# Head 0's masks and the exponentials' table moved into the projection, the value bias's products with Wout moved four heads back: one block of attention and experts, one core

## The chip, the core and the metric

The kernel runs on one core of a Trainium2 chip. The metric is the device time of one execution in microseconds; several executions are timed and their median is taken. One more execution is recorded by the hardware profiler, and all rows below come from it.

## The reference

For x of shape (8, 512, 256): every token is normalised (mean and variance over its 256 values), and to x are added an attention and a mixture of experts, both computed from the normalised tokens.

```python
xn = _layernorm(x)
# attention: 16 heads of 16 columns, a band of 64 tokens to either side
q, k, v = split(xn @ Wqkv + bqkv)          # per head
scores = q @ k.T * 16 ** -0.5
scores = where(abs(i - j) <= 64, scores, lowest)
att = (softmax(scores) @ v) @ Wout + bout
# experts: the two best of 8 by xn @ router_w + router_b, softmax over the two
h = relu(xn @ w1[e] + b1[e]); y = h @ w2[e] + b2[e]
out = x + att + sum(gate * y)
```

All matrices are float32. The kernel reaches float32's precision by splitting an operand into a rounded part ("hi") and a residue ("lo") and adding three products.

## The kernel before, in words

Three functions are written one behind the other for the five engines, each engine with its own list of instructions and semaphores between them; no barrier stands between the functions, so an engine goes on into the next function as soon as its own list and its waits allow.

`norm_project` loops over the 8 batches of 512 tokens. For every batch it normalises, transposes the tokens, and computes q and k in four blocks of 128 rows (m = 0 to 3), the values in four token tiles, and the router's logits beside the values. A block of q or k is finished by ScalarE, which adds the bias and rounds (L455), and by VectorE, which takes the residue (L392); two tiles of values at a time are rounded by ScalarE (L460) and their residue taken by VectorE (L400). VectorE's last work of a batch is the logits (L405, L409). SyncE stores the normalised rows (L210) and q and k (L235), and loads a stack of four heads of q and k at a time (L86, L89).

`attend` loops over batches b and heads n = 0 to 15; batch 0 and the last one are written out, those between are a loop on the chip. The work of one head passes through four engines:

1. TensorE computes the scores inside the band (L1171 to L1175).
2. VectorE adds the mask and takes the row minimum of the negated scores, in four pieces (L875); two pieces make a half.
3. ScalarE takes the exponentials in four pieces (L1091), which also gives the sums.
4. TensorE transposes the weights in seven pieces, four and three (L1185).
5. ScalarE rounds them out of PSUM in two parts (L1104), VectorE takes the residues (L886).
6. TensorE multiplies them with the head's values (L1201), which GpSimd has spread into place (L821, L822).

The order is written out by hand. For head n TensorE's list has: transposes of n, scores of n + 3, weighted values of n - 1. ScalarE's has: rounding of n, second half of the exponentials of n + 1, first half of those of n + 2. VectorE's has, for both halves: residue of n, masks of n + 3. Ahead of the loop TensorE computes the scores of heads 0, 1 and 2, VectorE masks heads 0, 1 and 2, and ScalarE takes the exponentials of head 0 and the first half of head 1's.

Batch 0 carries further work between the heads: the router's top two on VectorE (`find_top`, at heads 3, 4, 5, 6, 11 and 12), and a constant for the output. The values are used without their bias; since the weights of a row add up to one, the bias's product with Wout is a constant row, which is added to bout once. For that SyncE loads Wout, bout and the values' bias (L665 to L667), TensorE multiplies (L1274, at head 1), ScalarE rounds Wout (L1129, at head 2), and VectorE takes Wout's residue and adds the constant (L1041, L1044, at head 3). GpSimd reads the sum at head 14.

The table of ScalarE's functions is loaded by an instruction that the compiler puts ahead of an activation that needs another table than the active one.

`experts` then runs 39 steps of 256 rows each.

## Time and profile before

| | us |
|---|---|
| median of 3 timed runs | 938.47 |
| lowest and highest | 937.49, 938.86 |
| the profiled execution's own time | 936.41 |
| its span, from the first to the last instruction | 934.7 |
| mean granted TensorE clock | 0.994 |

The span is what the rows below lie in; times in them count from its start. The projection takes the first 92 us, attention the time to about 480, the experts the rest.

### The profile page before, as it was taken

Reading aid. Unit: us, or ns where it says so; the run is one execution under the profiler, and the core shown is the slowest. Engines: PE = TensorE matmul, PEld = TensorE weight load, DVE = VectorE, ACT = ScalarE, POOL = GpSimd, SP = SyncE. Lnnn points to the kernel's source line nnn. Section 1 sums busy time; section 2 is a strip of 40 time slices with the busy share of each in tenths; the row PEclk is TensorE's granted clock in tenths of the full one; section 3 lists DMA queues with packets and bytes.
Section 4 is the critical chain, followed back from the end, with each engine's and each line's share of the span. In section 5 each row is a group of like instructions: output and inputs, shape, how many; then the busy total and the mean of one; then the engine's idle time right before and its main releaser. Section 6 shows DMA issues by size and latency. Waiting matters only on the chain.

```text
span 934.7 us, 27577 instructions
## 1 busy us (share of the span) xinstructions
PE 896.4 (96%) x7684; PEld 870.2 (93%) x7684; DVE 826.1 (88%) x2173; ACT 739.4 (79%) x1983; POOL 492.4 (53%) x700
## 2 busy tenths in 40 slices
PE   5999799999999999999999999999999999999996
PEld 4888689889999999999989999999999999999996
DVE  6886899998888888888878999999999999999995
ACT  3555899889999999999977777777777777777773
POOL 5220123145555555555555666656666665666663
PEclk9999999999999999999999999999999999999999
DMA  4989523434444444444335222222212222222210
GB/s 138 337 312 305 166 70 115 128 95 137 140 134 137 137 134 139 134 136 147 107 94 163 44 37 45 42 41 37 34 30 50 47 45 45 36 45 36 39 20 1
DMA packets 69884, 95.34 MB, mean 102 GB/s; under 512 B 15565, under 2 KB 48976, under 8 KB 69712
## 3 DMA queue, kind: packets, MB, share of 16 engines
q1 hardware_dynamic: 52816, 77.97, 27.0%
q0 software_dynamic: 17024, 16.88, 11.2%
q8 instruction: 17, 0.28, 0.1%
q14 instruction: 27, 0.22, 0.1%
HBM read 62.91 MB, written 35.53 MB: 105 GB/s over the span
## 4 chain that ended last, share of the span: by engine, by line
PE 72%; DVE 12%; issue 5%; ACT 5%; SPq 3%; DMA 1%; POOL 1%; DVEq 0%; ACTq 0%; POOLq 0%
PE ps_experts L1597 23%; PE ps_experts L1581 22%; PE ps_attend L1201 9%; PE ps_attend L1185 6%; DVE weights_qkv L875 4%; DVE work L886 3%; PE ps_project L508 3%; ACT weights_qkv L1091 3%; PE ps_attend L1171 3%; PE ps_attend L1233 2%; ACT work L1104 2%; SPq L235 1%; PE ps_project L486 1%; PE ps_experts L1568 1%; PE ps_attend L1210 1%
## 5 line engine op out<-in xcount | busy, mean ns | idle before, releaser
L1091 ACT ACTIVATE weights_qkv<-weights_qkv,low 128x256 f32<-128x256 f32 (+1 forms) x512 | 240.2, 480 | 1.0 <-DVE low L875 1.0
L1523 ACT ACTIVATE hid<-ps_experts,b_s 128x256 f32<-128x256 f32 x312 | 131.0, 473 | 113.1 <-PE ps_experts L1581 82.2
L1581 PE MATMUL ps_experts<-work,q_st 128*128 128x256 f32 x1872 | 219.0, 276 | 0.1
L1581 PEld LDWEIGHTS ps_experts<-work,q_st 128*128 128x128 f32 x1872 | 215.3, 188 | 0.3 <-issue 0.3
L1419 POOL DMA_INDIRECT out<-y,target x78 | 137.4, 1761 | 110.9 <-DVE y L1490 95.6
L886 DVE TENSOR_TENSOR work<-ps_attend,work 128x512 fp32r<-128x512 f32 (+1 forms) x256 | 158.4, 620 | 38.9 <-ACT work L1104 38.4
L1201 PE MATMUL ps_attend<-work,v_m 128*80 128x256 f32 (+7 forms) x1536 | 186.4, 270 | 2.2 <-DVE inv_t L899 1.7
L1597 PE MATMUL ps_experts<-v_m,work 128*128 128x256 f32 x624 | 175.4, 281 | 1.2 <-DVE split L1465 1.1
L1201 PEld LDWEIGHTS ps_attend<-work,v_m 128*80 128x80 f32 (+3 forms) x1536 | 169.9, 161 | 3.9 <-issue 3.9
L1597 PE MATMUL ps_experts<-k_st,work 128*128 128x256 f32 x624 | 172.6, 277 | 0.0
L1597 PE MATMUL ps_experts<-v_m,split 128*128 128x256 f32 x624 | 172.4, 276 | 0.0
L875 DVE CUSTOM_DVE_ANT_0 weights_qkv<-ps_attend,band 128x256 f32<-128x256 f32 x384 | 150.1, 416 | 4.1 <-PE ps_attend L1175 2.3
L1104 ACT ACTIVATE work<-ps_attend 128x512 fp32r<-128x512 f32 (+1 forms) x256 | 127.3, 544 | 17.5 <-PE ps_attend L1185 16.0
L1185 PE MATMUL ps_attend<-ident,weights_qkv 128*128 128x128 f32 x896 | 129.0, 279 | 11.4 <-DVE work L886 7.6
L1185 PEld LDWEIGHTS ps_attend<-ident,weights_qkv 128*128 128x128 f32 x896 | 98.1, 141 | 23.4 <-DVE work L886 12.3
L1597 PEld LDWEIGHTS ps_experts<-v_m,work 128*128 128x128 f32 x624 | 117.1, 188 | 1.5 <-issue 1.3
L1597 PEld LDWEIGHTS ps_experts<-v_m,split 128*128 128x128 f32 x624 | 117.2, 188 | 0.0
L1597 PEld LDWEIGHTS ps_experts<-k_st,work 128*128 128x128 f32 x624 | 117.1, 188 | 0.0
L821 POOL MEMSET v_m<- 128x128 f32 x128 | 26.5, 207 | 170.5 <-PE ps_attend L1201 152.9
L1465 DVE TENSOR_TENSOR split<-hid,work 128x512 fp32r<-128x512 f32 x156 | 108.0, 692 | 5.3
L1091 ACT ACTIVATION_READ_ACCUMULATOR weights_qkv<-weights_qkv,low 128x1 f32 x512 | 101.5, 198 | 0.0
L1463 DVE CAST work<-hid 128x512 fp32r<-128x512 f32 x156 | 75.9, 486 | 23.3 <-ACT hid L1523 20.0
(181 smaller groups left out, 1695.5 us busy)
## 6 DMA issues: line engine op xcount, KB each, us to landing
weights_qkv<-in_w SPq DMA_DIRECT2D x15, 1024.0 KB, 5.7
qk_hi<-weights_qkv SPq DMA_DIRECT2D x16, 512.0 KB, 5.5
qk_lo<-weights_qkv SPq DMA_DIRECT2D x16, 512.0 KB, 6.1
q_st<-qk_hi SPq DMA_DIRECT2D x128, 64.0 KB
k_st<-qk_hi SPq DMA_DIRECT2D x128, 64.0 KB
xn_rows<-weights_qkv SPq DMA_DIRECT2D x8, 512.0 KB, 5.2
k_st<-qk_lo SPq DMA_DIRECT2D x64, 64.0 KB
q_st<-qk_lo SPq DMA_DIRECT2D x64, 64.0 KB
```

Source lines behind the costliest of these rows:

```text
L875: ins = v.tensor_tensor_reduce(out=wt[:, ring, cols], in0=ps[:, bank, cols.start % 512:(cols.stop - 1) % 512 + 1], in1=edge[:] if i == TB ...
L886: v.tensor_tensor(lo[:, f:l], ps[:, bank_t[h], 0:l - f], hi[:, f:l].bitcast(F32), ALU.subtract).then_inc(s_plo, 1)
L1091: ins = act.activation(wt[:, ring, at_tile(i)], wt[:, ring, at_tile(i)], ACT.Exp, bias=low[:, ring, i:i + 1], scale=-1.0, accum_out=total[ ...
L1104: act.activation(pt[:, k % 2, 0, f:l], ps[:, bank_t[h], 0:l - f], ACT.Copy).then_inc(s_phi, 1)
L1185: ins = pe.transpose(ps[:, bank_t[n // TB], n % TB * P:(n % TB + 1) * P], wt[:, ring, f:f + P], g.ident[:])
L1201: ins = pe.matmul(ps[0:rows, bank_o, o:o + z - a], v_m[:, ring, vv, t, 0:rows], w[:, a:z], start=(j == 0 and t == 0 and p == 0), stop=(j = ...
L1419: pool.indirect_dma_start(out_tokens, bass.IndirectOffsetOnAxis(ap=target[:, h:h + 1], axis=0), y[:, h], None, bounds_check=T - 1, oob_is_ ...
L1463: v.tensor_copy(h_hi[:, 2 * n:2 * n + 2], hid[:, n % 2]).then_inc(s_hhi, 1)
L1465: v.tensor_tensor(h_lo[:, 2 * n:2 * n + 2], hid[:, n % 2], h_hi[:, 2 * n:2 * n + 2].bitcast(F32), ALU.subtract).then_inc(s_h, 1)
L1523: ins = act.activation(hid[:, n % 2, j], ps[:, bank_h[n], j * ROWS:(j + 1) * ROWS], ACT.Relu, bias=b1[:, ds(e * FC + 2 * n + j, 1)])
L1581: ins = pe.matmul(ps[:, bank_h[m // 2], m % 2 * ROWS:(m % 2 + 1) * ROWS], w[:, c, m * P:(m + 1) * P], xx[:, c, :], start=(k == 0), stop=(k ...
L1597: ins = pe.matmul(ps[:, bank_y[h], 0:D], a[:, m, h * P:(h + 1) * P], w[:, m, :], start=(m == 0 and k == 0), stop=(m == FC - 1 and k == 2))
```

## The change

It moves four things and adds one small activation.

- In the last batch of the projection VectorE masks head 0's scores between the residue of the last block of k (m = 3) and the residue of the last two tiles of values. It waits there for the mask's constants, for the stores of all normalised rows, and for head 0's scores. The masks of heads 1 and 2 stay at the head of attention.
- ScalarE, in the last batch of the projection, behind the copy of the first two tiles of values (m = 2), takes one exponential of a column of 128 values into a tile `warm` that nothing reads. The table of the exponentials is thereby needed there.
- The products of the values' bias with Wout go from head 1 to head 5 of batch 0, the rounding of Wout from head 2 to head 5, its residue and the constant's sum from head 3 to head 6.
- The mask becomes a function of its own (`mask_scores`), and the PSUM and the masked weights get one name for all three functions; the instructions themselves stay as they are.

```diff
--- before.py
+++ after.py
@@ -91,6 +91,20 @@
                          ).then_inc(g.s_stack[ring], 16)
 
 
+def at_tile(i):
+    return slice(2 * P * i, 2 * P * i + (P if i == TB - 1 else 2 * P))
+
+
+def mask_scores(v, g, ps, k, ring, half):
+    for i in (2 * half, 2 * half + 1):
+        cols = at_tile(i)
+        ins = v.tensor_tensor_reduce(
+            out=g.wt[:, ring, cols], in0=ps[:, 2 * (k % 2) + i // 2, cols.start % 512:(cols.stop - 1) % 512 + 1],
+            in1=g.edge[:] if i == TB - 1 else g.band[:], scale=1.0, scalar=FAR, op0=ALU.add, op1=ALU.min,
+            accum_out=g.low[:, ring, i:i + 1])
+    return ins
+
+
 def norm_project(nc, g):
 
 
...
@@ -130,6 +144,7 @@
         xt_hi = g.split
         xt_lo = g.work[:, 0:2 * DC * N].rearrange("p (r c n) -> p r c n", r=2, c=DC)
         lg = sb("lg", [P, TB, E])
+        warm = sb("warm", [P, 1])
 
         s_wqkv = sem("s_wqkv", "sp")
         s_w = sem("s_w", "sp")
@@ -394,6 +409,12 @@
                                                op0=ALU.add, op1=ALU.subtract).then_inc(s_qklo, 1)
                         if m == 1 and more(b, 2):
                             statistics(b + 2, par)
+                        if m == 2 * DC - 1 and not more(b, 1):
+                            v.wait_ge(s_const, 5 + START)
+                            v.wait_ge(s_xnout, 16 * B + START)
+                            v.wait_ge(g.later["s_s"], 1 + START)
+                            for half in range(2):
+                                mask_scores(v, g, ps, 0, 0, half).then_inc(g.later["s_low"], 1)
                         if m >= DC:
                             n = m - DC
                             v.wait_ge(s_vhi, 2 * b + n + 1 + START)
@@ -460,6 +481,8 @@
                             act.activation(g.v_of(b, 0, 2 * n).bitcast(F32R), v_tiles(n), ACT.Copy).then_inc(s_vhi, 1)
                         if m == DC and more(b, 2):
                             variance_root(b + 2)
+                        if m == DC and not more(b, 1):
+                            act.activation(warm[:], b_s[:, 0:1], ACT.Exp)
 
                 each_batch(act, batch)
 
...
@@ -869,15 +889,7 @@
                         if not fresh:
                             v.wait_ge(s_t, 2 * (m - WT + 1) + START)
                             v.sem_inc(g.tick, 1)
-                    for i in (2 * half, 2 * half + 1):
-                        cols = at_tile(i)
-                        bank = bank_s[k % 2][i // 2]
-                        ins = v.tensor_tensor_reduce(
-                            out=wt[:, ring, cols], in0=ps[:, bank, cols.start % 512:(cols.stop - 1) % 512 + 1],
-                            in1=edge[:] if i == TB - 1 else band[:], scale=1.0, scalar=FAR, op0=ALU.add, op1=ALU.min,
-                            accum_out=low[:, ring, i:i + 1])
-                        if i % 2:
-                            ins.then_inc(s_low, 1)
+                    mask_scores(v, g, ps, k, ring, half).then_inc(s_low, 1)
 
                 def lo_of_weights(b, k, h):
                     m, (hi, lo) = heads * b + k, (pt[:, k % 2, 0], pt[:, k % 2, 1])
@@ -1004,9 +1016,7 @@
                     v.wait_ge(s_rank, 19 + START)
                     v.tensor_scalar(g.step_expert[:], expert_f[:], float(E - 1), None, ALU.min).then_inc(s_named, 1)
 
-                v.wait_ge(g.projection["s_const"], 5 + START)
-                v.wait_ge(g.projection["s_xnout"], 16 * B + START)
-                for k in range(WT - 1):
+                for k in range(1, WT - 1):
                     for half in range(2):
                         mask(0, k, half, True)
 
@@ -1036,7 +1046,7 @@
                             lo_of_weights(b, n, half)
                             if not (last and n + 3 >= heads):
                                 mask(b, n + 3, half, first and n == 0)
-                        if first and n == 3:
+                        if first and n == 6:
                             v.wait_ge(s_wohi, 1 + START)
                             v.tensor_tensor(wo_lo[:], wo_raw, wo_hi[:].bitcast(F32), ALU.subtract
                                             ).then_inc(s_wolo, 1)
@@ -1124,7 +1134,7 @@
                         if first and n == 13:
                             act.wait_ge(s_gap, 1 + START)
                             act.activation(ratio[:], ratio[:], ACT.Exp).then_inc(s_ratio, 1)
-                        if first and n == 2:
+                        if first and n == 5:
                             act.wait_ge(s_in, 48 + START)
                             act.activation(wo_hi[:], wo_raw, ACT.Copy).then_inc(s_wohi, 1)
                         if not (last and n + 2 >= heads):
@@ -1268,7 +1278,7 @@
                                 pe.sem_inc(g.tick, 1)
                             at = (0, 3, 6, 8, 10, 12)
                             project(b - 1, n // HC, range(at[n % HC - 1], at[n % HC]))
-                        if first and n == 1:
+                        if first and n == 5:
                             pe.wait_ge(s_in, 48 + START)
                             for c in range(DC):
                                 ins = pe.matmul(ps[:, bank_m, 0:D], b_v[:, c:c + 1].to_broadcast([P, P]),
...
```

## Rows read from the trace of the kernel before

**Rows 1.** Page, busy time of the engines over the span, instructions.

```profile
PE 896.4 (96%) x7684; PEld 870.2 (93%) x7684; DVE 826.1 (88%) x2173; ACT 739.4 (79%) x1983; POOL 492.4 (53%) x700
```

**Rows 2.** Chain of waits, 60 to 112 us: start, length, what.

```profile
97.65 6.17 DMA b_v<-in_bqkv
...
107.37 0.52 ACT wo_hi L1129
```

**Rows 3.** Timeline of ScalarE: start, length, line, operation, tiles, [idle before, releaser].

```profile
51.98 0.20 ACT L421 ACTIVATE root<-var 128x4 f32<-128x4 f32 x1
...
89.19 0.60 ACT L460 ACTIVATE weights_qkv<-ps_project 128x512 fp32r<-128x512 f32 x1
90.57 0.69 ACT L455 ACTIVATE weights_qkv<-ps_project,b_qk_scaled 128x512 fp32r<-128x512 f32 x1 [0.79 <-PE ps_project L508]
92.05 0.60 ACT L460 ACTIVATE weights_qkv<-ps_project 128x512 fp32r<-128x512 f32 x1 [0.78 <-PE ps_project L486]
92.66 1.28 ACT L1091 ACT_TABLE_LOAD   x1
94.90 0.51 ACT L1091 ACTIVATE weights_qkv<-weights_qkv,low 128x256 f32<-128x256 f32 x1 [0.96 <-DVE low L875]
...
96.78 0.49 ACT L1091 ACTIVATE weights_qkv<-weights_qkv,low 128x256 f32<-128x256 f32 x1
...
97.89 1.14 ACT L1104 ACTIVATE work<-ps_attend 128x512 fp32r<-128x512 f32 x2
...
105.53 0.98 ACT L1104 ACTIVATE work<-ps_attend 128x512 fp32r<-128x512 f32 x2 [1.71 <-PE ps_attend L1185]
```

**Rows 4.** Timeline of VectorE at the seam, same columns.

```profile
91.30 0.75 DVE L392 SCALAR_TENSOR_TENSOR weights_qkv<-ps_project,b_qk_scaled,weights_qkv 128x512 fp32r<-128x512 f32 x1 [0.77 <-ACT weights_qkv L455]
92.68 0.69 DVE L400 TENSOR_TENSOR weights_qkv<-ps_project,weights_qkv 128x512 fp32r<-128x512 f32 x1 [0.63 <-ACT weights_qkv L460]
93.28 0.18 DVE L405 TENSOR_TENSOR lg<-ps_project,rb 128x32 f32<-128x32 f32 x1
93.50 0.19 DVE L409 TENSOR_TENSOR weights_qkv<-ps_project,lg 128x32 f32<-128x32 f32 x1
94.09 0.42 DVE L875 CUSTOM_DVE_ANT_0 weights_qkv<-ps_attend,band 128x256 f32<-128x256 f32 x1 [0.40 <-DVE weights_qkv L409]
...
95.34 0.42 DVE L875 CUSTOM_DVE_ANT_0 weights_qkv<-ps_attend,band 128x256 f32<-128x256 f32 x1
...
106.16 0.69 DVE L886 TENSOR_TENSOR work<-ps_attend,work 128x512 fp32r<-128x512 f32 x1 [2.14 <-ACT work L1104]
```

**Rows 5.** Timeline of TensorE at the seam, same columns.

```profile
92.26 0.23 PE L1175 MATMUL ps_attend<-k_st,q_st 128*80 128x128 f32 x1
...
95.48 0.62 PE L1171 MATMUL ps_attend<-k_st,q_st 128*128 128x256 f32 x3 [2.45 <-DVE low L875]
...
97.02 1.47 PE L1185 MATMUL ps_attend<-ident,weights_qkv 128*128 128x128 f32 x7 [0.79 <-ACT weights_qkv L1091]
...
103.86 1.13 PE L1274 MATMUL ps_attend<-weights_qkv,b_v 128*128 128x256 f32 x4 [0.78 <-DMA b_v<-in_bqkv]
104.83 0.93 PE L1185 MATMUL ps_attend<-ident,weights_qkv 128*128 128x128 f32 x7
```

**Rows 6.** Line 210, stores of the normalised rows: issues, landing.

```profile
L210 SPq DMA_DIRECT2D xn_rows<-weights_qkv x8: 395/424/1004, 10.9 to 85.6; - x8
...
DMA to landing us min/median/max: 4.4/5.2/7.0
```

**Rows 7.** Busy us by engine in heads 2 to 7, granted clock, DMA.

```profile
106.16:124.14 17.98, 15.76 (x137) 14.13 (x136) 17.76 (x68) 16.41 (x59) 2.81 (x11) 1.00 0.23 62
```

**Rows 8.** Timelines of TensorE and VectorE at head 6.

```profile
117.48 0.63 PE L1185 MATMUL ps_attend<-ident,weights_qkv 128*128 128x128 f32 x4
...
119.75 0.68 DVE L886 TENSOR_TENSOR work<-ps_attend,work 128x512 fp32r<-128x512 f32 x1
```

**Rows 9.** Busy us by engine and granted clock, 98 to 100 us.

```profile
98.00:100.00 2.00, 1.43 (x9) 1.24 (x7) 1.29 (x4) 1.96 (x7) 0.00 (x0) 0.50 0.97 305
```

More of the change, by code:

```diff
@@ L109, in sem @@
             return by[engine][-1]
-        ps = ctx.enter_context(nc.psum_tensor("ps_project", [P, 8, 512], F32))
+        ps = g.ps
         w_raw = sb("w_raw", [P, DC, 3 * D])
@@ L550, in attend @@
         WT = 4
-        ps = ctx.enter_context(nc.psum_tensor("ps_attend", [P, 8, 512], F32))
+        ps = g.ps
         wo_hi = sb("wo_hi", [P, DC, D], F32R)
@@ L577, in attend @@
         spare = g.spare
-        wt = g.pool[:, spare:spare + WT * SPAN].rearrange("p (r w) -> p r w", r=WT)
+        wt = g.wt
         wo_raw = g.pool[:, spare + WT * SPAN:spare + WT * SPAN + DC * D].rearrange("p (c d) -> p c d", c=DC)
@@ L651, in half_of @@
             return slice(2 * P * h, 2 * P * (h + 1))
-        def at_tile(i):
-            return slice(W * i, W * i + (P if i == TB - 1 else W))
         def each_batch(eng, batch):
@@ L1315, in dma_sem @@
             return ctx.enter_context(nc.semaphore(name))
-        ps = ctx.enter_context(nc.psum_tensor("ps_experts", [P, 8, 512], F32))
+        ps = g.ps
         w1_hi, w1_lo, w2_hi, w2_lo = g.w1_hi, g.w1_lo, g.w2_hi, g.w2_lo
@@ L1619, in build @@
         start = g.spare - B * per_batch
+        g.wt = g.pool[:, g.spare:g.spare + 4 * 7 * P].rearrange("p (r w) -> p r w", r=4)
         g.ident = sb("ident", [P, P])
@@ L1681, in build @@
         g.lo_rows = g.lo_dram.rearrange("b w (a h r) c n -> b w c h r a n", h=2, r=DH)
+        g.ps = ctx.enter_context(nc.psum_tensor("ps", [P, 8, 512], F32))
         g.q_st = sb("q_st", [P, 4 * GP * QW + HALF], F32R)
```

## The prediction

> **What bounds the kernel now.** The page's head [rows 1] says that TensorE is busy 96% of the span; for most of the kernel it is the bound. That is a mean, and the change works only on the seam between projection and attention and on the first heads of batch 0, so I went on to the chain of waits there [rows 2]. The reader is to see that it doesn't run through TensorE's work at this place: the load of the values' bias, issued last on SyncE's queue, takes 6.17 us, and head 2 stands behind the matmuls that wait for it. The timelines by engine say what that costs. ScalarE stands still for 1.71 us ahead of head 2's rounding (L1104) and VectorE for 2.14 us ahead of the subtraction behind it [rows 3, 4], while TensorE shows only 0.78 us of idle time and then 0.97 us of the products, up to head 2's transposes at 104.83 [rows 5]. Before that ScalarE hardly pauses from its first exponential on; what is late is its start, 94.90, though head 0's scores end at 92.26 + 0.23 = 92.49 [rows 3, 5]. So there are two places to gain: the start of head 0 and the wait for the bias.
>
> Below, M0 is the start of head 0's masks and M1 that of head 1's (94.09 and 95.34 now); times are of the profiled execution.
>
> **The table load and the small exponential.** Now the load takes 1.28 us at 92.66, right behind the last copy of the values, and the first exponential comes at 94.90 after 0.96 us of waiting for VectorE [rows 3]: as things are the load costs nothing. The change puts it behind the copy that ends at 89.19 + 0.60 = 89.79, into an idle stretch of 0.79 us. 89.79 + 1.28 = 91.07. A small activation is 0.20 long [rows 3], and the next one starts before its end: neighbours overlap by some 0.09 (92.68 + 0.69 against 93.28 [rows 4]), so I count 0.11. The last bias addition (L455) then starts at about 91.19 instead of 90.57, 0.62 late; of the 1.39 us the idle stretch covers the rest. What is late next: the residue L392 on VectorE, 91.92 instead of 91.30; behind it head 1's scores (they wait for that residue, and are wanted only at M1) and SyncE's last two stores of q and k, by about 0.1 (its queue was full until then). The last copy of the values isn't moved: its matmuls end at about 92.0 anyway.
>
> Unknown is whether a load costs its neighbours more than its own 1.28 us. From below: the copy before it ends at 92.65 and the load starts at 92.66, nothing between. From above: the exponential started 2.24 us after the load did, just when VectorE released it. I take 1.28, since the idle time there has a releaser of its own; 0.96 more stays for the range.
>
> The Trainium skill, ScalarE: Activation LUTs, section "What ACT_TABLE_LOAD costs", speaks against the move: 1283 ns and a drain of about 1380 ns, 2.66 us for every switch of set. The trace has the 1283 ns, but its first exponential, 2.24 us after the load began, leaves no room for all of that drain behind it. By the page M0 and all that hangs on it would be 1.38 us later than in my sum.
>
> **Head 0's masks ahead of the last values.** They add three waits on VectorE. The masks' constants are long made. The stores of the normalised rows took at most 7.0 us to land and the last is issued at 85.6 [rows 6], so 92.6 at the latest. Head 0's scores end at 92.49. The residue (L392) ends at 91.92 + 0.75 - 0.09 = 92.58. These come together, and with some hundredths for the waits M0 is about 92.65 instead of 94.09.
>
> Queued behind the masks are the last values' residue (L400) and the logits (L405, L409). The masks take 95.34 - 94.09 = 1.25; the rest, by the rows' own spacing, 93.50 - 92.68 = 0.82 and 94.09 - 93.50 = 0.59 [rows 4]. M1 is 92.65 + 1.25 + 0.82 + 0.59 = 95.31, against 95.34: **head 1's masks don't move**. VectorE gains the 0.63 us for which it stood ahead of L400, and the late L392 takes it away again. The values' residue is 1.2 us late; GpSimd copies them behind it for head 0's weighted values, which come 7 us later. The logits end at about 94.9, and TensorE waits for them ahead of its first transposes, which the exponentials release at 95.6. Both are covered, the second by 0.7 us; without that cover the transposes would be late by what is missing.
>
> With head 0's masks 1.44 us earlier its exponentials start at 93.46 and its transposes at 95.58 instead of 97.02. But ScalarE's order puts half of head 1's exponentials ahead of head 0's rounding, and those wait for M1: 95.31 + 0.81 (as 94.90 stands to 94.09) = 96.12 instead of 96.78. The rounding follows 1.11 later, at 97.23 instead of 97.89 [rows 3]. So the start is worth **0.66 us**, not 1.44. VectorE ends the masks of heads 1 and 2 at 95.31 + 2.50 = 97.81, about when the first rounded half is there, so it follows without loss.
>
> **The bias's products four heads later.** From 97.23 on ScalarE has work back to back until (105.53 - 1.71) - 0.66 = 103.16. TensorE ends head 0's weighted values at (103.86 - 0.78) - 0.66 = 102.42 and can go on at once with head 2's transposes, whose first half takes 105.53 - 104.83 = 0.70: 103.12. So head 2's rounding starts at 103.16 instead of 105.53, and the whole **1.71 us** of ScalarE's idle time are gone. Together 0.66 + 1.71 = 2.37.
>
> At head 5 the products cost 0.97 us of TensorE and the rounding of Wout 0.52 us of ScalarE [rows 2]; its residue and the bias's sum leave head 3 of VectorE's list and come back, the same length, at head 6. Nothing is saved in work. What bounds there is VectorE, which also has the router's top two: busy 17.76 of 17.98 us, ScalarE 16.41, TensorE 15.76 [rows 7]. ScalarE's 0.52 fit into its 1.57 us of free time. TensorE's 0.97 are covered so: head 6's transposes would start at 117.48 + 0.97 = 118.45 in the old timing, half of them take 0.63 and their rounding half of 1.14, so 119.65, and VectorE's subtraction isn't due before 119.75, as a step of the router stands ahead of it [rows 3, 8]. With that cover gone, up to 0.97 + 0.52 = 1.49 us would come back. I take nothing.
>
> Issues of SyncE and GpSimd don't change in number or order; the loads of the third stack now follow directly on the bias's issue at 97.65, and the head that wants them comes over 10 us later. Everything behind head 7 should be a pure shift.
>
> **The rivals.**
> First, **the load costs more**, up to 2.24 us, or a further load follows because the bias addition's function has to be brought back. For it: all its lateness goes straight into M0. Against it: the wait for VectorE in [rows 3]. At 2.24 the gain is 2.37 - 0.96 = 1.41, 937.1; with a second load of 1.28 it is 1.09, 937.4. By the skill's figure it would be 0.99, 937.5. If a load also stays where it was, nothing more is lost: it would end before 94, and head 0's exponentials still end before head 1's are released.
>
> Second, **the moved work isn't hidden** at heads 5 and 6. For it: TensorE goes from head 4's weighted values to head 6's transposes without idle time, and I find only 0.1 us of room behind it. The gain is then 2.37 - 1.49 = 0.88, 937.6 at worst.
>
> Third, on the other side, **TensorE's clock**. After TensorE stood for 2.45 and 0.79 us [rows 5] the granted clock is at 0.50, 1.2 of 2.4 GHz [rows 9], and seven transposes last 1.47 us that last 0.93 later on. In the new order TensorE still has gaps (by my times 93.4 to 94.0, 94.7 to 95.6, 97.4 to 99.3), and the low stretch can lie elsewhere. In six heads TensorE is busy for 15.76 us [rows 7], 2.6 a head at full clock, about half of it weighted values, and 5.2 at half. If the low stretch covers head 0's weighted values, they take 1.3 longer and the gain falls to about 1.1, 937.4. From one whole head at the low level beyond those of now the gain is used up, and with two (2 x 2.6) the kernel is 2.8 slower, 941.3. For it: nothing in the change keeps TensorE busier than now. Against it: the clock is back at 1.00 behind the bias's wait [rows 7], and two of the gaps get shorter.
>
> **How the numbers follow.** The profiled execution took 936.41 us, 1.71 more than its span, and lies 2.06 under the median of the timed runs; the sum is a shift, so 936.41 becomes 934.04 and the median 938.47 - 2.37 = **936.1**. Chances: this forecast 0.63, dearer load 0.13, moved work not hidden 0.10, clock with a smaller gain 0.09, clock and slower 0.05. Upward the range goes to 938.0, over the prices of the first two rivals and the milder clock with some of the timed runs' own spread (1.37 from end to end); downward to 935.2, by the 0.22 us that VectorE stands in [rows 7] and half of that spread. 0.2% is 1.9 us, about what a measurement of this kernel can tell from no change, and the forecast lies only 0.5 beyond it: faster by more 0.60 (nearly all of the forecast's share), within it 0.34, slower 0.06.
>
> **What would show it.** Right: one load at about 89.8 and none later; L455 near 91.2; M0 near 92.65 and M1 still near 95.3; first transposes near 95.6; head 0's rounding near 97.2; no wait for the bias's load anywhere; head 2's rounding near 103.2; VectorE without idle time from there to head 7; the products behind head 4's weighted values with no new gap on VectorE. Wrong: M1 later than 95.6, a granted clock of 0.5 beyond 101, VectorE waiting at head 6, or a later stage that gives the shift back.

## The result, and the profile after

The changed kernel takes 935.48 us in the median of 22 runs (932.82 to 938.59), the kernel before 937.68 in as many runs beside it, so the medians lie 2.2 us apart. The ratio of the runs is 0.9972, with a 95% interval of 0.9962 to 0.9982; that is 2.6 us less (1.7 to 3.6). The forecast was 2.4 less and 936.1. It started from three runs of the kernel before whose median is 0.8 us above that of the 22; from 937.68 its 2.37 would have led to 935.3.

The profiled execution took 934.85 us, 1.56 less than that of before. How the gain arises looks different in the trace than forecast, and the four views below say where. First, the timeline of ScalarE at the seam (start, length, line, operation, tiles, idle before and releaser); the lines of the code have moved by some: L476 was L455, L481 L460, L1101 L1091, L1114 L1104.

```profile
87.91 0.60 ACT L481 ACTIVATE weights_qkv<-ps 128x512 fp32r<-128x512 f32 x1
88.53 1.28 ACT L485 ACT_TABLE_LOAD   x1
89.83 0.20 ACT L485 ACTIVATE warm<-b_qk_scaled 128x1 f32<-128x1 f32 x1
89.94 0.67 ACT L476 ACTIVATE weights_qkv<-ps,b_qk_scaled 128x512 fp32r<-128x512 f32 x1
90.77 0.60 ACT L481 ACTIVATE weights_qkv<-ps 128x512 fp32r<-128x512 f32 x1 [0.16 <-PE ps L509]
92.22 0.51 ACT L1101 ACTIVATE weights_qkv<-weights_qkv,low 128x256 f32<-128x256 f32 x1 [0.85 <-DVE low L101]
...
95.77 0.95 ACT L1114 ACTIVATE work<-ps 128x512 fp32r<-128x512 f32 x2
...
98.47 0.96 ACT L1114 ACTIVATE work<-ps 128x512 fp32r<-128x512 f32 x2
...
102.77 0.98 ACT L1114 ACTIVATE work<-ps 128x512 fp32r<-128x512 f32 x2 [1.48 <-PE ps L1195]
```

One load stands behind the copy of the first values and none later. The small exponential starts 0.02 us after its end, and the last bias addition 0.11 behind that; it has no idle time before it and the copy of the last values 0.16, where both stood for 0.78 us and more in [rows 3]. Head 0's exponentials begin at 92.22, its rounding at 95.77. But ahead of head 2's rounding ScalarE still stands for 1.48 us, and the releaser is TensorE. The timelines of VectorE and of TensorE:

```profile
90.64 0.75 DVE L407 SCALAR_TENSOR_TENSOR weights_qkv<-ps,b_qk_scaled,weights_qkv 128x512 fp32r<-128x512 f32 x1 [1.39 <-ACT weights_qkv L476]
91.41 0.42 DVE L101 CUSTOM_DVE_ANT_0 weights_qkv<-ps,band 128x256 f32<-128x256 f32 x1
...
92.66 0.69 DVE L421 TENSOR_TENSOR weights_qkv<-ps,weights_qkv 128x512 fp32r<-128x512 f32 x1
...
93.95 0.42 DVE L101 CUSTOM_DVE_ANT_0 weights_qkv<-ps,band 128x256 f32<-128x256 f32 x1 [0.29 <-DVE weights_qkv L430]
...
103.41 0.69 DVE L898 TENSOR_TENSOR work<-ps,work 128x512 fp32r<-128x512 f32 x1 [1.92 <-ACT work L1114]
```

```profile
90.57 0.52 PE L1181 MATMUL ps<-k_st,q_st 128*128 128x256 f32 x3
...
92.80 0.62 PE L1181 MATMUL ps<-k_st,q_st 128*128 128x256 f32 x3 [0.60 <-DVE low L101]
...
94.33 0.95 PE L1195 MATMUL ps<-ident,weights_qkv 128*128 128x128 f32 x7 [0.79 <-ACT weights_qkv L1101]
...
97.65 1.25 PE L1195 MATMUL ps<-ident,weights_qkv 128*128 128x128 f32 x7 [1.55 <-ACT weights_qkv L1101]
...
99.22 2.60 PE L1211 MATMUL ps<-work,v_m 128*128 128x192 f32 x12
101.62 1.42 PE L1195 MATMUL ps<-ident,weights_qkv 128*128 128x128 f32 x7
```

No bias is waited for behind head 0's weighted values (99.22), but they last 2.60 us. The windows of the same stretch (busy us by engine, granted TensorE clock, DMA share, GB/s) say why:

```profile
98.00:99.00 1.00, 0.96 (x9) 0.72 (x8) 0.84 (x5) 1.00 (x5) 0.00 (x0) 1.00 1.02 322
99.00:100.00 1.00, 1.00 (x9) 1.00 (x8) 0.91 (x2) 1.00 (x5) 0.00 (x0) 0.61 0.94 201
100.00:101.00 1.00, 1.00 (x7) 1.00 (x6) 1.00 (x6) 1.00 (x5) 0.00 (x0) 0.50 1.01 203
101.00:102.00 1.00, 1.00 (x7) 1.00 (x6) 0.48 (x4) 0.29 (x2) 0.02 (x1) 0.50 0.75 152
...
103.00:104.00 1.00, 1.00 (x12) 1.00 (x11) 0.59 (x1) 1.00 (x3) 0.00 (x0) 1.00 0.62 142
```

The granted clock is at 0.50, 1.2 of 2.4 GHz, just while the weighted values run, after TensorE had stood for 0.60, 0.79 and 1.55 us. In the trace of before the low stretch lay ahead of them [rows 9] and ended before the bias's wait did.

The whole timeline of the changed trace lies earlier already before the seam: head 0's scores start at 90.57 instead of 91.84. The projection's code ahead of them is the same; in the trace of before the granted clock is at 0.50 from 19 to 22 us, and in this one it is 1.00 there. So that places can be compared across traces I count from the start of head 0's scores, called S below. S isn't a matter of the change: in the three of all thirteen traces that have a low stretch near 20 us, two of them of changed kernels, it is 91.84 to 91.88, and in the others 90.34 to 90.57. In that count head 0's rounding moved from 6.05 to 5.20, head 2's from 13.69 to 12.20, head 10's from 38.66 (130.50) to 36.98 (127.55): the first heads are 1.7 us shorter, not 2.4. Then batch 1 gives 1.4 us back, at another low stretch:

```profile
169.00:171.00 2.00, 2.00 (x14) 2.00 (x12) 1.26 (x6) 0.63 (x4) 0.90 (x3) 0.53 0.28 92
```

### The profile page after: what moved, and what is told of

Its sections match the earlier page's. It is cut to its first block, busy times and chain, and to the rows that moved or that the text cites. A ratio compares the mean times of both kernels' runs of the same rounds, so it can differ in the third digit from the quotient of the medians.

```text
span 933.1 us, 27578 instructions
## 1 busy us (share of the span) xinstructions
PE 896.4 (96%) x7684; PEld 870.4 (93%) x7684; DVE 822.8 (88%) x2173; ACT 739.3 (79%) x1984; POOL 492.7 (53%) x700
## 4 chain that ended last, share of the span: by engine, by line
PE 79%; DVE 12%; issue 5%; ACT 3%; POOL 1%; DMA 0%; DVEq 0%; ACTq 0%; POOLq 0%; SPq 0%
PE ps L1607 23%; PE ps L1591 22%; PE ps L1211 11%; PE ps L1195 7%; PE ps L531 4%; DVE weights_qkv L101 4%; PE ps L1181 3%; DVE work L898 3%; PE ps L509 2%; PE ps L1243 2%; PE ps L1578 1%; ACT weights_qkv L1101 1%; PE ps L498 1%; ACT work L1114 1%; PE ps L1220 1%
## 5 line engine op out<-in xcount | busy, mean ns | idle before, releaser
L1101 ACT ACTIVATE weights_qkv<-weights_qkv,low 128x256 f32<-128x256 f32 (+1 forms) x512 | 240.2, 480 | 1.4 <-DVE low L101 1.4
L1533 ACT ACTIVATE hid<-ps,b_s 128x256 f32<-128x256 f32 x312 | 131.0, 473 | 113.1 <-PE ps L1591 89.9
L1591 PE MATMUL ps<-work,q_st 128*128 128x256 f32 x1872 | 219.0, 276 | 0.1
L1591 PEld LDWEIGHTS ps<-work,q_st 128*128 128x128 f32 x1872 | 215.3, 188 | 0.3 <-issue 0.3
L898 DVE TENSOR_TENSOR work<-ps,work 128x512 fp32r<-128x512 f32 (+1 forms) x256 | 158.5, 620 | 38.6 <-ACT work L1114 28.1
L1211 PE MATMUL ps<-work,v_m 128*80 128x256 f32 (+7 forms) x1536 | 188.5, 272 | 2.2 <-issue 0.8
L1607 PE MATMUL ps<-v_m,work 128*128 128x256 f32 x624 | 175.4, 281 | 1.2 <-DVE split L1475 1.1
L1211 PEld LDWEIGHTS ps<-work,v_m 128*80 128x80 f32 (+3 forms) x1536 | 171.8, 162 | 3.9 <-issue 3.9
L1607 PE MATMUL ps<-k_st,work 128*128 128x256 f32 x624 | 172.6, 277 | 0.0
L1607 PE MATMUL ps<-v_m,split 128*128 128x256 f32 x624 | 172.4, 276 | 0.0
L101 DVE CUSTOM_DVE_ANT_0 weights_qkv<-ps,band 128x256 f32<-128x256 f32 x384 | 150.2, 417 | 4.5 <-PE ps L1185 2.9
L1114 ACT ACTIVATE work<-ps 128x512 fp32r<-128x512 f32 (+1 forms) x256 | 126.9, 543 | 18.2 <-PE ps L1195 16.9
L1101 ACT ACTIVATION_READ_ACCUMULATOR weights_qkv<-weights_qkv,low 128x1 f32 x512 | 101.4, 198 | 0.0
```

Of the source, the lines that this page charges most:

```text
L101: ins = v.tensor_tensor_reduce(out=g.wt[:, ring, cols], in0=ps[:, 2 * (k % 2) + i // 2, cols.start % 512:(cols.stop - 1) % 512 + 1], in1=g ...
L898: v.tensor_tensor(lo[:, f:l], ps[:, bank_t[h], 0:l - f], hi[:, f:l].bitcast(F32), ALU.subtract).then_inc(s_plo, 1)
L1101: ins = act.activation(wt[:, ring, at_tile(i)], wt[:, ring, at_tile(i)], ACT.Exp, bias=low[:, ring, i:i + 1], scale=-1.0, accum_out=total[ ...
L1114: act.activation(pt[:, k % 2, 0, f:l], ps[:, bank_t[h], 0:l - f], ACT.Copy).then_inc(s_phi, 1)
L1211: ins = pe.matmul(ps[0:rows, bank_o, o:o + z - a], v_m[:, ring, vv, t, 0:rows], w[:, a:z], start=(j == 0 and t == 0 and p == 0), stop=(j = ...
L1533: ins = act.activation(hid[:, n % 2, j], ps[:, bank_h[n], j * ROWS:(j + 1) * ROWS], ACT.Relu, bias=b1[:, ds(e * FC + 2 * n + j, 1)])
```

## The experiments

The marks of every trace, worked out from the starts of the rows (us; S on the profile's own scale, the rest from S). In a filled kernel TensorE has added work in its gaps, shown below.

| trace | S | head 0's rounding | head 2's | head 10's | clock at the seam |
|---|---|---|---|---|---|
| before | 91.84 | 6.05 | 13.69 | 38.66 | low ahead of head 0's weighted values |
| the change | 90.57 | 5.20 | 12.20 | 36.98 | low under them |
| the change, again | 90.56 | 5.20 | 10.67 | 35.44 | full |
| products only | 90.34 | 6.30 | 14.01 | 38.78 | low from head 2's scores to past them |
| seam only | 90.34 | 5.20 | 13.47 | 38.44 | low ahead of and under them |
| without early load | 91.86 | 5.19 | 11.85 | 36.61 | low ahead of and under their first half |
| change, filled | 90.55 | 5.20 | 10.67 | 35.44 | full |
| before, filled | 90.48 | 5.93 | 14.08 | 39.05 | full |
| products only, filled | 90.41 | 5.92 | 11.34 | 36.11 | full |
| without early load, filled | 90.50 | 5.20 | 10.67 | 35.45 | full |
| change, filled, again | 90.50 | 5.20 | 10.67 | 35.44 | full |
| residue later, filled | 91.88 | 5.20 | 10.66 | 34.83 | full |
| two heads masked, filled | 90.41 | 5.31 | 10.75 | 35.50 | full |

And the timed runs, each with the ratio to the kernel before and its 95% interval:

| kernel | median us | runs | ratio |
|---|---|---|---|
| the change, again | 935.08 | 12 | 0.9975 (0.9963 to 0.9987) |
| products only | 936.10 | 12 | 0.9979 (0.9968 to 0.9990) |
| seam only | 937.45 | 11 | 0.9999 (0.9990 to 1.0009) |
| without early load | 935.52 | 12 | 0.9980 (0.9968 to 0.9992) |
| change, filled | 933.44 | 5 | 0.9947 (0.9934 to 0.9960) |
| change, filled, again | 934.92 | 5 | 0.9965 (0.9952 to 0.9978) |
| before, filled | 936.95 | 12 | 0.9994 (0.9983 to 1.0005) |
| products only, filled | 934.93 | 11 | 0.9967 (0.9956 to 0.9978) |
| without early load, filled | 934.73 | 12 | 0.9971 (0.9959 to 0.9984) |
| residue later, filled | 933.47 | 5 | 0.9956 (0.9943 to 0.9969) |
| two heads masked, filled | 934.09 | 6 | 0.9961 (0.9948 to 0.9975) |

Among the kernels with the products moved most intervals overlap; the marks in the traces are what tells these apart.

**The products alone.** The kernel before with three numbers changed: VectorE's residue of Wout and the sum, ScalarE's rounding of Wout, and TensorE's products.

```diff
-                        if first and n == 3:
+                        if first and n == 6:
...
-                        if first and n == 2:
+                        if first and n == 5:
...
-                        if first and n == 1:
+                        if first and n == 5:
```

> Only the products, the rounding of Wout and its residue are moved (to heads 5, 5, 6); masks and table load stay as before. S is the start of head 0's scores in each trace. The account of the forecast: head 0's rounding stays at S + 6.05; ScalarE no longer stands ahead of head 2, whose rounding comes at S + 11.98 instead of 13.69; at head 10 the gain is 1.7 us. The clock's account: TensorE's gaps are those of before, so the low stretch lies about where it lay before, from S + 5.5 to S + 8.9, ahead of the weighted values, and these two edits alone gain as much as the whole change showed in its trace (1.7 us at head 10). If head 2's rounding is later than S + 13, the first account is wrong.

Neither expectation held in the trace. The clock was low from head 2's scores on, for longer than in any other trace, and head 2's rounding came at S + 14.01, later than before and than the S + 13 beyond which the forecast's account was to be wrong. ScalarE waits there for TensorE, as in the changed kernel, and not for a load (timeline of ScalarE; windows):

```profile
104.35 0.98 ACT L1104 ACTIVATE work<-ps_attend 128x512 fp32r<-128x512 f32 x2 [1.52 <-PE ps_attend L1185]
```

```profile
94.00:96.00 2.00, 1.71 (x8) 1.55 (x9) 1.91 (x13) 2.00 (x10) 0.00 (x0) 0.50 1.02 408
...
98.00:100.00 2.00, 1.43 (x7) 1.25 (x7) 1.80 (x9) 1.78 (x9) 0.00 (x0) 0.50 0.99 261
...
102.00:104.00 2.00, 2.00 (x13) 2.00 (x13) 1.35 (x7) 0.83 (x4) 0.11 (x1) 0.56 0.59 148
```

Yet the timed runs are faster than before (0.9979). So what these edits are worth depends on the execution: this profile shows an execution in which they were worth nothing (it took 938.74 us), and the runs another mean.

**The seam alone.** The changed kernel with the three numbers of the products as before.

> Only head 0's masks and the table load are moved; the products stay at head 1, the rounding at head 2. If the two gains are independent, head 0's rounding comes at S + 5.2 to 5.4 (S + 6.05 before), head 2's at S + 13.0 instead of 13.69, and about 0.7 us stays at head 10. The rival: the bias lands when SyncE's queue brings it, at the same time as before, so head 2's rounding stays at S + 13.5 to 13.7 and nothing is gained; the early start is worth something only with the products away.

The rival held in the time, 0.9999. Head 0's rounding comes as early as with the whole change (5.20), head 2's at S + 13.47; 0.22 us are left at head 2, and as much at head 10. Here the clock was low as well, and in this execution it took the rest, not the bias: the weighted values last 2.54 us, and TensorE goes on to the products without idle time (TensorE):

```profile
99.85 2.54 PE L1211 MATMUL ps<-work,v_m 128*128 128x192 f32 x12
102.23 1.04 PE L1284 MATMUL ps<-weights_qkv,b_v 128*128 128x256 f32 x4
```

ScalarE stood 2.26 us ahead of head 2. So the runs show no gain from the early start without the products' move (0.9990 to 1.0009); the rival's reason, the wait for the bias, isn't in this trace.

**Without the early load.** The changed kernel less these lines:

```diff
-                        if m == DC and not more(b, 1):
-                            act.activation(warm[:], b_s[:, 0:1], ACT.Exp)
```

> The whole change without the small exponential, so the table load falls back to its place behind the last copy of the values. If the load's move carries part of the gain, head 0's rounding comes at S + 5.9 to 6.1 instead of 5.2. The rival: the load is hidden at either place, since head 1's masks and not head 0's exponentials set head 0's rounding; then head 0's rounding is at S + 5.1 to 5.3, the last bias addition is 0.6 us earlier than with the load ahead of it, and the time is that of the whole change within 0.2 us at head 10.

The rival held: head 0's rounding at 5.19. Head 2's and head 10's are earlier than in the change's first trace, as less of the low stretch lay under the weighted values (1.81 us instead of 2.60). The clean comparison is the filled one below.

**The change, filled.** Transposes of the identity in TensorE's gaps, 4 ahead of head 0's own and 12 ahead of head 1's. Nothing reads them:

```diff
+                def keep_busy(count):
+                    for k in range(count):
+                        pe.transpose(ps[:, bank_m, k % TB * P:(k % TB + 1) * P], g.ident[:], g.ident[:])
+
+                keep_busy(4)
...
                             scores(b, n + 3)
+                        if not after_first:
+                            keep_busy(12)
```

> The whole change, and 4 + 12 further transposes of the identity on TensorE, into a bank that is free there, in the two gaps ahead of the transposes of heads 0 and 1 (nothing reads them). The clock's account: TensorE is busy through the seam, its granted clock stays at 1.00 from S to S + 12, head 0's weighted values take 1.5 instead of 2.60 us, head 2's rounding comes at S + 11.3 to 11.5 instead of 12.20, and at head 10 the gain over the kernel before is 2.4 to 2.6 instead of 1.7 us. The rival: the clock falls as it likes, or the added transposes delay the heads' own; then head 2's rounding is at S + 12.2 or later.

The clock's account held. Timeline of TensorE and windows:

```profile
95.92 1.50 PE L1259 MATMUL ps<-ident 128*128 128x128 f32 x12
...
99.20 1.48 PE L1211 MATMUL ps<-work,v_m 128*128 128x192 f32 x12
100.52 1.00 PE L1195 MATMUL ps<-ident,weights_qkv 128*128 128x128 f32 x7
```

```profile
99.00:101.00 2.00, 2.00 (x21) 1.91 (x20) 1.93 (x7) 2.00 (x9) 0.16 (x2) 1.00 0.96 168
```

Head 0's weighted values take 1.48 us, head 2's rounding comes at S + 10.67, and 3.22 us of the 38.66 are saved at head 10.

**Before, filled.** Transposes of the identity in the kernel before, where its gaps are: 14 ahead of head 2's scores, 6 behind them, 4 behind head 3's. TensorE's wait for the logits goes ahead of head 2's scores with them.

> The kernel before with nothing but added transposes of the identity on TensorE (14 ahead of head 2's scores, 6 behind them, 4 behind head 3's; nothing reads them). S is the start of head 0's scores. If the clock alone made the filled kernel fast, this one is fast too: about 933.5 us, head 10's rounding 3 us earlier than the S + 38.66 of before. The account that the bias's wait bounds before, and that the clock matters only once it is gone: granted clock 1.00 at the seam, head 0's rounding at S + 6.0, head 2's at S + 13.4 to 13.7, head 10's at S + 38.3 to 38.7, and the time within 0.1% of before.

The time didn't move clear of its interval (0.9994), and head 10's rounding came no earlier (39.05): no gain from the clock alone shows as long as the bias is waited for. ScalarE and TensorE:

```profile
104.56 0.98 ACT L1104 ACTIVATE work<-ps_attend 128x512 fp32r<-128x512 f32 x2 [2.62 <-PE ps_attend L1185]
```

```profile
102.89 1.13 PE L1282 MATMUL ps_attend<-weights_qkv,b_v 128*128 128x256 f32 x4 [1.61 <-DMA b_v<-in_bqkv]
103.85 0.93 PE L1185 MATMUL ps_attend<-ident,weights_qkv 128*128 128x128 f32 x7
```

With a full clock TensorE and ScalarE are earlier at the wait and stand longer, 1.61 and 2.62 us instead of 0.78 and 1.71 [rows 3, 5]. Head 2's rounding came later than I expected, at S + 14.08, since the bias lands when SyncE's queue has it and not by S; on the profile's own scale it moved from 105.53 to 104.56, less than S did.

**The products alone, filled.**

> Only the products, the rounding and its residue moved, and the same 14 + 6 + 4 transposes of the identity on TensorE (nothing reads them). With the clock held, the two edits should show their own worth: head 0's rounding at S + 6.0, head 2's at S + 11.4 to 11.7 instead of 14.01 without the filling, head 10's at S + 36.2 to 36.5, 2.2 to 2.4 less than before; against the filled whole change (35.44) the masks would then be worth 0.8 to 1.0. If head 2's rounding stays at 13 or later, it was not the clock that kept the products' move from gaining.

Held, and by more than expected: head 2's rounding at S + 11.34, head 10's at 36.11. ScalarE has no idle time there:

```profile
99.04 0.96 ACT L1104 ACTIVATE work<-ps_attend 128x512 fp32r<-128x512 f32 x2
...
101.75 0.97 ACT L1104 ACTIVATE work<-ps_attend 128x512 fp32r<-128x512 f32 x2
```

Against the filled kernel before that is 2.74 us at head 2 and 2.94 at head 10. Against the filled whole change (35.44) 0.67 are left for masks and load, though these two aren't filled alike (24 and 16 transposes).

**The change without the early load, filled.**

> The whole change without the small exponential, with 4 + 12 transposes of the identity on TensorE as in the filled whole change (nothing reads them). If the early load is worth nothing, all marks lie within 0.1 us of the filled whole change: head 0's rounding at S + 5.2, head 2's at S + 10.7, head 10's at S + 35.4, and the time is 933.5. If it has a price (the last bias addition is 0.6 us later with it), this one is earlier by up to 0.3; if it has a gain, later by 0.5 or more.

All marks of the table lie within 0.01 us of the filled change, S aside. The load at its old place, ScalarE:

```profile
91.32 1.28 ACT L1099 ACT_TABLE_LOAD   x1
92.61 0.51 ACT L1099 ACTIVATE weights_qkv<-weights_qkv,low 128x256 f32<-128x256 f32 x1
...
95.70 0.95 ACT L1112 ACTIVATE work<-ps 128x512 fp32r<-128x512 f32 x2
```

The first exponential starts 0.01 us behind the load, at S + 2.11 instead of S + 1.65 with the early load, and the rounding isn't later. So the masks are worth the 0.66 between 36.11 and 35.45, as far as kernels with different filling can tell, and the early load nothing.

**The change again.** The same kernel, a second profile.

> The changed kernel once more, for a second profile and more timed runs. If the low stretch of TensorE's clock at the seam belongs to this order of work, it is there again between S + 5 and S + 13, with head 0's weighted values above 2 us and head 2's rounding at S + 11.8 to 12.5 or later; the timed runs spread as before, from about 933 to 939. If the first profile was an accident, the clock stays at 1.00 there and head 2's rounding is at S + 10.7.

The second account held in this profile: no low stretch at the seam (TensorE, ScalarE).

```profile
99.21 1.49 PE L1211 MATMUL ps<-work,v_m 128*128 128x192 f32 x12
100.53 1.00 PE L1195 MATMUL ps<-ident,weights_qkv 128*128 128x128 f32 x7
```

```profile
101.23 0.98 ACT L1114 ACTIVATE work<-ps 128x512 fp32r<-128x512 f32 x2
```

The rows up to 99.21 lie within 0.01 us of those of the first profile, and from there one kernel runs two ways: weighted values of 1.49 or 2.60 us, ScalarE without idle time or with 1.48, head 10 at 35.44 or 36.98. The low stretch at the seam costs this kernel 1.5 us, and it comes in some executions.

**The filled change again, and two variants of it.** Wout's residue on VectorE at head 10 instead of head 6, while the constant's sum stays at head 6; and head 1's masks in the projection too, with 2 + 12 added transposes instead of 4 + 12:

```diff
-                        if first and n == 6:
+                        if first and n == 10:
                             v.wait_ge(s_wohi, 1 + START)
...
+                        if first and n == 6:
                             v.wait_ge(s_bias, 1 + START)
```

```diff
-                            v.wait_ge(g.later["s_s"], 1 + START)
-                            for half in range(2):
-                                mask_scores(v, g, ps, 0, 0, half).then_inc(g.later["s_low"], 1)
+                            for k in range(2):
+                                v.wait_ge(g.later["s_s"], k + 1 + START)
+                                for half in range(2):
+                                    mask_scores(v, g, ps, k, k, half).then_inc(g.later["s_low"], 1)
...
-                for k in range(1, WT - 1):
+                for k in range(2, WT - 1):
```

> The filled whole change once more (4 + 12 transposes of the identity, nothing reads them), for more timed runs: it ran only five times. If holding TensorE busy through the seam is worth something beyond the change, the ratio to before is 0.996 or less and the runs spread less than the change's own (932.8 to 938.6). If the five runs were luck, the ratio is 0.9975 like the change. In the profile the clock is 1.00 from S to S + 13, head 2's rounding at S + 10.7, head 10's at S + 35.4.

> As the filled whole change, but Wout's residue (0.60 us of VectorE) comes at head 10 instead of head 6, out of the stretch with the router's top two. If VectorE bounds heads 3 to 6 and has room behind them, head 7's rounding or its residue on VectorE comes up to 0.6 earlier than in the filled change (head 7 at S + 25.82, head 13 at S + 43.93) and 0.2 to 0.6 stays at head 13. The rival: the residue is covered where it is, and nothing moves by more than 0.1.

> The whole change with head 1's masks moved into the projection as well, ahead of the last values' residue, and 2 + 12 transposes of the identity as filling (nothing reads them). By the forecast head 0's rounding waits for head 1's masks alone: with these 1.4 us earlier it comes at S + 4.7 to 5.0 instead of 5.20, held then by the logits, which are 1.25 us later and stand ahead of head 0's transposes. The rival: VectorE's list is as long as before and bounds heads 3 to 6, so head 10's rounding stays at S + 35.4 within 0.1; if ScalarE's chain bounds, it is 0.2 to 0.5 earlier.

The filled change repeats its marks to 0.01 us. Its ratio, 0.9965 (0.9952 to 0.9978), lies between the two expectations; with the first five runs (0.9947) it is faster than before without doubt, but whether it is faster than the unfilled change in the mean of many runs (0.9972, 0.9975) is not settled by intervals that overlap, though every filled kernel has a lower ratio than the same kernel unfilled. What the traces show: the clock was low at the seam in five of the six unfilled ones and in none of the seven filled ones. The later residue leaves head 7 where it was (25.81 against 25.82) and gains 0.6 at head 10 (34.83 against 35.44) that is gone behind its new place, at head 13 (43.92 against 43.93). So neither account held: the residue's 0.6 us of VectorE aren't covered at head 6, and they come back at head 10. With two heads masked head 0's rounding is 0.11 later instead of earlier, S + 5.31, as its transposes now wait for the logits (TensorE, released by VectorE's last logits); head 10's stays within 0.1 (35.50), as the rival had it:

```profile
94.81 0.44 PE L1256 MATMUL ps<-ident 128*128 128x128 f32 x2 [1.41 <-DVE weights_qkv L431]
95.09 0.93 PE L1196 MATMUL ps<-ident,weights_qkv 128*128 128x128 f32 x7
```

## Why the prediction was right or wrong

**Right: the seam's start.** By S the steps came within 0.2 us: L455 was to start at S - 0.65 and did at -0.63, M0 at S + 0.81 and came at 0.84, M1 at 3.47 and came at 3.38, the first transposes at 3.74 and came at 3.76, head 0's rounding at 5.39 and came at 5.20. The masks' worth was to be 0.66 and is 0.66 at head 10 (the products alone, filled, against the filled change without early load, with different filling); at head 0's rounding it is 0.72 there and 0.85 between the two first traces. M1 hardly moves (S + 3.50 before, 3.38 after), and head 0's exponentials are earlier by more than its rounding. That the rounding waits for head 1's masks the experiment with two heads masked doesn't confirm, as another wait took their place. It shows that the logits were covered only by a little, as the prediction said: with later logits the transposes are late. The Trainium skill's 2.66 us for a switch of set (ScalarE: Activation LUTs, section "What ACT_TABLE_LOAD costs") isn't what this kernel pays: the next activation starts 0.02 us behind the load in the change's trace and 0.01 in that of the filled change without early load, so the load's own 1.28 is the price.

**Superfluous: the early load.** The prediction counted it as a part of the start, and noted that a load at the old place would cost nothing either. The second is what the traces show: at head 10 the kernels with and without it differ by 0.01 us (35.44 and 35.45).

**Wrong: "the whole 1.71 us of ScalarE's idle time are gone".** That term was taken from a trace whose clock was low at the seam, and it was applied to a kernel whose clock was to behave alike. Both fail. With a full clock the wait for the bias is 2.62 us of ScalarE, not 1.71. Of the difference 0.52 is work ahead of it that the low stretch had made late, which the wait hid (it begins at S + 11.46 instead of 11.98), and 0.39 is a later end of the wait in that execution (14.08 instead of 13.69). The products' move is then worth 2.94 us at head 10, and with the masks 3.6, against the filled kernel before; against its trace without filling it is 2.55 and 3.22. With a low stretch under head 0's weighted values 1.48 of ScalarE's idle time come back, released by TensorE, and the change gains 1.7. The forecast of 2.4 lies between the two and describes neither. That the runs come out so near it (2.6, from 1.7 to 3.6) is luck: by these traces they are a mean over executions of both kinds. The milder form of the third rival, with a share of 0.09 and a gain of 1.1, happened in the profiled execution, with 1.5 us as its price, and two of the prediction's own signs of being wrong came: a granted clock of 0.5 beyond 101 us, and a later stage that gives a part back.

The timed runs fit that, without proving it. Sorted by the mean granted clock that each run shows, the change's 34 runs stand against the 34 of the kernel before that were timed beside the last 12 of them, as medians: at 0.997 or more 933.5 against 936.4 us (7 and 4 runs), from 0.994 to 0.996 935.4 against 937.5 (22 and 13), below 938.5 against 938.8 (5 and 17). The gain is 2.9, 2.1 and 0.3. The groups are small, a mean over a whole execution doesn't say where its low stretches lay, and the experts' own spread (last section) is in the times as well. In the traces the wait for the bias was a cushion for the clock, and the change takes the cushion away with the wait.

**Wrong: "the sum is a shift, so 936.41 becomes 934.04".** The profiled execution ended at 934.85, but not by a shift of 1.56: it was 1.27 us earlier at S already, 1.7 by the first heads, and 1.4 later again in batch 1, where the clock fell at heads 6 and 7. Of the twelve other traces four have that fall (the change's second, both of the filled change, the products alone) and eight don't, the kernel before among them. All five with it have the products moved, of ten that do; the three with the products at head 1 have none. No edit touches that place; why the clock falls there in some executions, and whether the change makes that likelier, stays open. Where it doesn't fall the shift holds. From S to the experts' first matmuls the kernel before takes 394.38 us, the change 394.11 and 392.63 in its two traces, and the filled change without early load, whose clock falls in neither place, 391.27: of its 3.2 us at head 10 it still has 3.1 there (TensorE: before, the change, its second profile, the filled one):

```profile
486.22 5.92 PE L1581 MATMUL ps_experts<-work,q_st 128*128 128x256 f32 x48
```

```profile
484.68 5.92 PE L1591 MATMUL ps<-work,q_st 128*128 128x256 f32 x48
```

```profile
483.19 5.92 PE L1591 MATMUL ps<-work,q_st 128*128 128x256 f32 x48
```

```profile
481.77 5.92 PE L1596 MATMUL ps<-work,q_st 128*128 128x256 f32 x48
```

And the median that I shifted was one of three runs, 0.8 above that of 22.

**Right: what was moved is nearly hidden.** From head 3 to head 10 the filled products' move takes 22.05 us and the filled kernel before 21.72, so 0.33 of the moved work comes back, of up to 1.49. Against that head 3 follows head 2 0.53 sooner without the rounding of Wout between them (2.72 against 3.25), which the sum had at nothing. VectorE has no idle time from head 2's residue to head 7, as forecast, with the products at 113.62 behind head 4's weighted values.

Not tried: filling ahead of the low stretch in batch 1 (its instructions stand in a loop over six batches, and would cost TensorE in five that don't need them), and moving the bias's load ahead in SyncE's queue.

## What to carry to other kernels

A wait that several engines share also swallows whatever made one of them late before it: its length in one trace is what remained of it there, not what its removal gives. Before pricing it, ask what runs right behind it once it is gone, and at which clock that engine would then run, with the gaps that the engine has ahead of it. A profile is one execution: take differences from a mark that both kernels have in common, and look at a second profile of the same kernel before a difference of a microsecond or two is explained.

## What the runs showed of the hardware that was not expected

TensorE's clock falls at the seam in some executions and not in others, with the same instructions at the same times within 0.01 us up to there, as the two profiles of the change show. It was low there in five of the six profiles without filling; with 14 to 24 transposes that nothing reads it stayed at 1.00 through the seam in all seven filled ones.

At a granted clock of 1.00 the experts' matmuls don't always run alike. In the same window the change's second profile has 174 matmuls in 20 us where the filled change has 180, and later both have 180 (windows of the second profile, then of the filled change):

```profile
500.00:520.00 20.00, 20.00 (x174) 20.00 (x173) 18.48 (x27) 13.80 (x25) 13.76 (x12) 1.00 0.36 63
...
700.00:720.00 20.00, 20.00 (x180) 20.00 (x179) 18.23 (x28) 15.12 (x28) 12.73 (x12) 1.00 0.28 44
```

```profile
500.00:520.00 20.00, 20.00 (x180) 20.00 (x179) 18.88 (x27) 14.27 (x26) 13.47 (x12) 1.00 0.33 55
...
700.00:720.00 20.00, 20.00 (x180) 20.00 (x179) 18.22 (x28) 16.24 (x30) 13.07 (x11) 1.00 0.25 40
```

From the experts' first matmuls to the end of the span the second profile takes 450.0 us and the filled change 448.5. Of all thirteen traces six take 448.4 to 448.9 and seven 449.7 to 450.7, among both kernels before and changed ones. That is about 1.5 us from one execution to the next, more than half of what the edits gain. What sets it, no run here shows.
